# A quantising two-layer kernel with its SBUF buffers moved to multiples of 64 bytes

### What is the reference?

```python
def l0(x, weight, scale_log, codebook, lora_A, lora_B):     # weight 1024x1024, codebook of 8
    lora_delta = lora_B @ lora_A * 0.5                      # rank 64
    cb = codebook / max(abs(codebook))
    scale = exp(scale_log)                                  # one for each 128 inputs
    normalized = (weight + lora_delta).reshape(O, I // 128, 128) / scale
    idx = searchsorted((cb[:-1] + cb[1:]) * 0.5, normalized, side='left')
    w = (cb[idx] - normalized) + normalized
    return x @ ((w * scale).reshape(O, I) + lora_delta).T

def l1(x, adapter_indices, W, lora_A, lora_B):              # rank 16, 16 adapters
    xr = einsum('bsi,bir->bsr', x, lora_A[adapter_indices])
    return einsum('bsi,io->bso', x, W) + einsum('bsr,bro->bso', xr, lora_B[adapter_indices])

x = x + l0(x, ...)          # x is 8 x 256 x 1024
x = x + l1(x, ...)
```

### What does the change do?

`ids` grows from 32 to 64 bytes in each partition, so that everything allocated behind it moves up by 32 bytes. `cbmax`, one of seven small buffers of 32 bytes each in front of `w_hi`, grows to 64 bytes, so that `w_hi`, `w_lo` and what lies over them move by 64 bytes. The filler of the late buffers grows with it. The DMA into `ids` names the eight entries that it fills.

```diff
-        ids = sb(ctx, "ids", [1, NB], i32)
+
+        LINE = 16
+        ids = sb(ctx, "ids", [1, LINE], i32)
         ident = sb(ctx, "ident", [P, P], f32)
...
-        cbmax = sb(one, "cbmax", [P, 2], f32)
+        cbmax = sb(one, "cbmax", [P, LINE], f32)
...
         WORDS = 2 * D + D + D + NN * SE + ND * SE + 2 * NM * SE // 4 + 3 * SE + 2 * D + 6 * SE + 9 * DT * G \
-            + 2 * NL + 4 * NL + NL
+            + 2 * NL + 4 * NL + LINE
...
-            sp.dma_start(ids[:], adapter).then_inc(ids_in, 16)
+            sp.dma_start(ids[:, 0:NB], adapter).then_inc(ids_in, 16)
```

### What does the profiler show before the change?

The page is one execution under the profiler, slowest core; times in us unless marked ns, Lnnn a source line. Parts: engine busy times, 40 slices in busy tenths (PEclk is TensorE's granted clock), DMA queues, the critical chain, the costliest instruction groups (busy, mean ns, idle before and its releaser), DMA issues.

```text
span 325.5 us, 4544 instructions
## 1 busy us (share of the span) xinstructions
PE 298.6 (92%) x1402; PEld 244.8 (75%) x1402; DVE 260.9 (80%) x431; ACT 170.3 (52%) x273; POOL 107.6 (33%) x101
## 2 busy tenths in 40 slices
PE   1485998898999999979999999999999999999995
PEld 1374777677888788867877888888888888888884
DVE  6999999999999999999994956838829559478341
ACT  3898987997888784568142423323423332233100
POOL 0699999499598947500000000000000000000000
PEclk9999899999999999999999999999999999999999
DMA  6973110211114000050218082170450630811102
GB/s 186 365 261 111 52 33 0 67 33 32 34 33 162 0 2 0 0 193 10 56 65 259 1 266 56 66 251 5 143 179 0 230 92 12 278 33 64 66 32 98
DMA packets 13330, 31.17 MB, mean 96 GB/s; under 512 B 2306, under 2 KB 7682, under 8 KB 12290
## 3 DMA queue, kind: packets, MB, share of 16 engines
q1 hardware_dynamic: 13314, 30.98, 28.7%
HBM read 22.58 MB, written 8.39 MB: 95 GB/s over the span
## 4 chain that ended last, share of the span: by engine, by line
PE 44%; DVE 11%; issue 2%; DMA 2%; ACT 0%; ACTq 0%; DVEq 0%; SPq 0%
PE acc L1417 9%; PE acc L1418 9%; PE acc L1416 9%; PE ps_u L1403 4%; PE q_ps L1416 3%; PE q_ps L1417 3%; PE q_ps L1418 3%; PE acc L1422 2%; DMA x_raw<-xT 2%; DVE t_lo L1046 1%; DVE x_lo L1058 1%; DVE t_raw L1041 1%; DVE s_whole L1083 1%; DVE s_whole L1067 1%; DVE b_lo L1035 1%
## 5 line engine op out<-in xcount | busy, mean ns | idle before, releaser
L969 DVE SCALAR_TENSOR_TENSOR q_ps<-mask,dcb,q_ps 128x512 f32<-128x512 uint8 x96 | 71.6, 746 | 1.7 <-ACT mask L636 0.7
L636 ACT ACTIVATE mask<-norm,negbrk 128x512 uint8<-128x512 f32 x96 | 61.6, 714 | 4.9 <-POOL norm L514 3.9
L1303 PE MATMUL acc<-w_hi,weff_lo 128*128 128x512 f32 x128 | 33.5, 396 | 1.4 <-POOL weff_lo L523 1.4
L1295 PE MATMUL acc<-w_hi,weff_hi 128*128 128x512 f32 x96 | 30.4, 397 | 1.4 <-ACT weff_hi L645 1.4
L1295 PE MATMUL acc<-w_lo,weff_hi 128*128 128x512 f32 x96 | 30.2, 395 | 0.0
L523 POOL TENSOR_TENSOR weff_lo<-quan,weff_hi 128x256 fp32r<-128x256 f32 x32 | 24.1, 775 | 14.8 <-ACT weff_hi L645 14.7
L1303 PEld LDWEIGHTS acc<-w_hi,weff_lo 128*128 128x128 f32 x128 | 23.2, 188 | 6.6 <-POOL weff_lo L523 1.9
L771 ACT ACTIVATE s_hi<-s_whole 128x1024 fp32r<-128x1024 f32 x8 | 8.5, 1062 | 35.9 <-DVE s_whole L1070 35.9
L775 ACT ACTIVATE s_hi<-s_whole 128x512 fp32r<-128x512 f32 x8 | 5.1, 632 | 42.3 <-DVE s_whole L1077 42.3
L1416 PE MATMUL acc<-t_hi,s_hi 128*128 128x512 f32 x64 | 25.1, 392 | 0.6 <-DVE y L1156 0.6
L1417 PE MATMUL acc<-t_lo,s_hi 128*128 128x512 f32 x64 | 25.4, 397 | 0.0
(11 more groups left out here) (169 smaller groups left out, 799.3 us busy)
## 6 DMA issues: line engine op xcount, KB each, us to landing
x_raw<-xT SPq DMA_DIRECT2D x8, 1024.0 KB, 5.8
y_out<-y SPq DMA_DIRECT2D x14, 512.0 KB, 2.8
stage<-w SPq DMA_DIRECT2D x8, 512.0 KB, 5.9
b_raw<-lora_b SPq DMA_DIRECT2D x64, 64.0 KB, 2.2
wraw<-weight SPq DMA_DIRECT2D x14, 256.0 KB, 2.8
y_out<-y SPq DMA_DIRECT2D x4, 256.0 KB, 2.0
stage<-weight SPq DMA_DIRECT2D x2, 256.0 KB, 7.1
stage<-lora_a SPq DMA_DIRECT2D x8, 64.0 KB, 3.0
```

The lines of the kernel that those rows point to most:

```text
L636: a.activation(mask[:, k % 2, i, :], norm[:, k % NN, :], ACT.Sign, bias=negbrk[:, i + 1:i + 2]).then_inc(mask_ready, 1)
L969: v.scalar_tensor_tensor(out=bank, in0=mask[:, k % 2, n - 1, :], scalar=dcb[:, n:n + 1], in1=bank, op0=ALU.mult, op1=ALU.add).then_inc(sel ...
L1295: t_.matmul(acc[2 * i + h][:], weff_hi[:, k % 3, t, i * P:(i + 1) * P], w[:, j * OP + t, h * HB:(h + 1) * HB], start=j == 0 and n == 0 and ...
L1303: last = t_.matmul(acc[2 * i + h][:], weff_lo[:, k % 3, t, i * P:(i + 1) * P], w_hi[:, j * OP + t, h * HB:(h + 1) * HB], start=False, stop ...
```

### How long did it take before?

| what | before |
|---|---|
| median of 3 runs | 327.93 us (327.9 to 328.02) |
| profiled execution | 327.42 us, span 325.5 us |
| TensorE matmul busy | 298.6 us (92%) |
| VectorE busy | 260.9 us (80%) |
| ScalarE busy | 170.3 us (52%) |
| GpSimd busy | 107.6 us (33%) |
| DMA | 31.17 MB, mean 96 GB/s |

### What did the forecast say?

VectorE was taken to set the pace up to about 137 us, TensorE after that. Engine terms of 0 and a likely DMA saving of 0.2 us gave 327.9 - 0.2 = 327.7 us, within 326.7 to 328.4.

### Did it help?

| what | before | after |
|---|---|---|
| median of 6 runs | 327.98 us | 324.86 us |
| ratio, with 95% interval | | 0.99 (0.9889 to 0.9912) |
| profiled execution, span | 325.5 us | 323.0 us |

What follows compares the result with a forecast made beforehand.

Steps and rivals of the forecast that it cites:

- no gain from alignment on VectorE and GpSimd: Aligned and shifted operations before: VectorE subtractions at L1046 2278 to 2293 ns, GpSimd 2414 against 2419 ns; effect under 1%.
- the engine terms of the sum: Time saved on the engines in both stages by the moved addresses, put at 0.
- the DMA as the only place for a gain: Loads, all said to land shifted before, had no aligned twin; 0 to 1.1 us would go, likely 0.2.
- 10.6 us of loads: One x_raw load, 5.8 us, plus first-load waits of VectorE, 3.0, and ScalarE, 1.8; 0 to 10% would go.
- The way to the other side: First-stage engines collide more: 1% on 71.6 us of mask products gives 328.6 us; chance of slower by over 0.2%, 0.12.

### Why was the prediction wrong?

**The main cause of the measured outcome:** the change brought the weights of every 512-column product and the matrix that streams through it to the same address modulo 256 bytes, and TensorE then starts a matmul every 227 ns where products with unlike addresses (mixed ones) had taken some 232 ns. Each of five batches that were timed became 0.36 us shorter, 1.8 us of the 2.5 us between the profiled executions. The first stage gained a little in the same way, by its product with the second layer's weights w. The multiple of 64 itself is worth nothing. With every large buffer 32 bytes off a multiple of 64 the kernel took 324.95 us, as fast as the changed one (324.86). With every large buffer on a multiple of 64, but the weights of TensorE moved by 64 bytes against most of the streaming matrices, it took 327.45 us, and moved by 256 bytes, 325.16.

**Right: no gain from alignment on VectorE and GpSimd.** The prediction set aligned and shifted operations of these engines side by side in the trace before and found them equal. After the change the mask products took 750 ns (746 before), the large subtractions at one line 2285 ns in the median (2284), GpSimd's split of w 2395 ns (2414).

**Wrong: "so whatever alignment does there is under 1%, and the engine terms of the sum are 0".** This is the step that failed, in two ways. First, it was drawn from VectorE and GpSimd and then put on TensorE too, which the same text names as the engine that sets the pace after 137 us. There, from the third batch on, TensorE has no idle time and 1% of a matmul is 1% of the time. Second, it asked of each buffer alone whether it is aligned, while the cost comes from a pair. In the trace before (t1 to t4, b11, b21 and b22 are the matrices that stream in the seven products of a batch) the product with t1, both operands 32 bytes off, ran at 227 ns from start to start once it had settled, and the product with t4, weights 32 bytes off and stream on a multiple of 64, at 232.5 ns. The busy time hides this: a matmul of either product is listed with some 390 to 400 ns, as its time overlaps the next one's. Only the distance between starts shows the pace. An estimate from these starts: twelve matmuls of t4 lose 0.07 us, and five of the seven products were mixed, so at most about 0.35 us a batch; the batches became 0.36 us shorter (22.23 to 21.87 us). Matmuls behind a mixed product were late as well: the product with b11, with equal addresses in both kernels, went from 2.75 to 2.72 us.

**Wrong: the DMA as the only place for a gain.** The prediction allowed 0 to 10% of 10.6 us of loads. VectorE's first wait for a load went from 3.0 to 3.4 us, ScalarE's stayed at 1.8, and a token load landed in 5.4 us instead of 5.8, off the path in most batches. The kernel whose large loads all land 32 bytes off had the whole gain (324.95 us), so none of it needs aligned loads. Nor was every load shifted before: by the sizes of the buffers the codebook, for which VectorE waits first, landed on a multiple of 64 before the change and 32 bytes off after it.

**The way to the other side did not come.** It was 1% on the mask products through more collisions of engines. They took 72.0 us in all instead of 71.6, and 71.1 to 72.9 us over the eight kernels, in no order of alignment. VectorE's last group of the first stage started at 127.5 us instead of 127.0, and its first wait for a load was 0.4 us longer. One collision became shorter instead: the sum that VectorE makes beside a subtraction of GpSimd at the end of that stage took 1.23 us instead of 2.12, since GpSimd, which waits for the product with w, was done earlier (in every kernel the sum ends 0.5 us behind GpSimd's subtraction). In the five kernels whose product with w has equal addresses this sum took 1.23 to 1.29 us, in the three others 2.00 to 2.12 us. The prediction had no term for it.

The Trainium skill bears on this in "SBUF — State Buffer", section "Who interferes with whom": it gives TensorE one read port for the moving operand and one for weight loads, "independent", and says that TensorE never waits on anyone. By that rule the pace would not depend on the two addresses; but with the pad of 64 bytes alone the product with t1 went from 227 to 233 ns a matmul, 2.6%, so here the measurement decides. That the weight load and the stream get in each other's way where they read is the likely reason, and it is argued, not shown. All weights of a batch had the same remainder in every kernel, so it also stays open whether a matmul's own weights count or those of its neighbour.

### What carries over to other kernels?

Where TensorE sets the pace, take the distance between the starts of its matmuls from the timeline, product by product, and not the mean time of one: two products of the same shape at different paces are a lead. Then see whether the weights and the streaming operand have the same address modulo 256 bytes; some bytes in a small buffer can be worth 1%, as here. A change of layout is judged by pairs of operands, not buffer by buffer.

### What did the runs show of the hardware?

- Streams of 512-column fp32r matmuls, each with its weight load, ran at 227 ns from start to start, once settled, with equal addresses modulo 256 bytes. With the weights 32, 64 or 128 bytes ahead in every matmul, the means of whole products were 232 to 234 ns; with unlike addresses in some matmuls only, 229 to 235 ns. Other distances were not tried.
- With all seven products of a batch mixed by 32 bytes, five batches took 111.96 us, against 109.35 with none mixed: 2.4%.
- A product with equal addresses takes some matmuls to find its pace behind a mixed one: with the pad of 64 bytes the twelve matmuls of t4, at distance 0, took 2.75 us and not 2.72. Behind 256-column matmuls it is so too: in the changed kernel the first six matmuls of t1 took 1.39 us, the last six 1.36.
- The same distances did not always cost the same: with the pad of 128 bytes the products with b21 and b22, both at distance 0 for the high part and 128 for the low part, took 2.80 and 2.75 us. Why is open.
- A sum of two SBUF operands on VectorE ended 0.54 to 0.55 us behind a GpSimd subtraction that ran beside it, in all eight kernels, whether it had begun 0.8 to 1.0 us after that subtraction (2.00 to 2.12 us long) or 1.7 (1.23 to 1.29 us).
